# The causal mask of the heads as products over 64 rows, in a transformer kernel on one core

**Profiler page.** One profiled execution on the slowest core, in us unless ns is written; L12 is line 12 of the kernel. 1 busy time (PEld: TensorE's weight loads), 2 busy tenths in 40 slices (PEclk: granted clock), 3 DMA queues, 4 the chain that ended last, 5 costly groups with the idle time before them and its releaser, 6 DMA issues. The chain is left out here.

```text
span 845.0 us, 20974 instructions
## 1 busy us (share of the span) xinstructions
PE 736.2 (87%) x7594; PEld 527.8 (62%) x7594; DVE 629.1 (74%) x1291; ACT 561.1 (66%) x1551; POOL 516.2 (61%) x496
## 2 busy tenths in 40 slices
PE   4887678636999999999999999999999999999752
PEld 3656566533667766766676667667767667676541
DVE  1577766653766688689879877997898699789963
ACT  1466656633767766777777777777777777776633
POOL 3566653531655677666857775785667568666821
PEclk9998888778999999999999999999999999999965
DMA  7500000000798887877778878977787877788720
GB/s 189 127 1 1 0 2 0 1 0 18 146 152 142 146 146 140 145 143 137 144 139 149 148 143 138 153 139 147 141 142 141 145 146 143 151 139 157 136 50 23
DMA packets 360614, 94.00 MB, mean 111 GB/s; under 512 B 347584, under 2 KB 360384, under 8 KB 360512
## 3 DMA queue, kind: packets, MB, share of 16 engines
q1 hardware_dynamic: 357248, 90.57, 59.3%
q10 hardware_dynamic: 3264, 2.10, 0.8%
HBM read 6.63 MB, written 2.10 MB: 10 GB/s over the span
## 5 line engine op out<-in xcount | busy, mean ns | idle before, releaser
L1022 POOL TENSOR_TENSOR prob_hl<-prob,prob_hl 128x768 f16<-128x768 f32 (+1 forms) x192 | 347.4, 1809 | 203.3 <-DVE prob_hl L962 203.1
L933 ACT ACTIVATE prob<-wide,neg_max 128x128 f32<-128x128 f32 (+3 forms) x512 | 264.1, 524 | 157.7 <-DVE neg_max L974 157.6
L974 DVE TENSOR_REDUCE neg_max<-wide 128x2 f32<-128x256 f32 (+3 forms) x256 | 204.6, 820 | 111.7 <-PE wide L851 110.8
L846 PE MATMUL wide<-k_sb,q_sb 64*128 64x128 f32 (+3 forms) x1024 | 190.1, 469 | 0.9 <-ACT k_sb L828 0.8
L962 DVE CAST prob_hl<-prob 128x768 f16<-128x768 f32 (+1 forms) x192 | 155.0, 807 | 0.6 <-ACT prob L933 0.5
L871 PE MATMUL bank<-v_hi,prob_t 128*128 128x64 f16 x1280 | 133.1, 194 | 13.8 <-DMA prob_t<-prob_hl 12.2
L873 PE MATMUL bank<-v_hi,prob_t 128*128 128x64 f16 x1280 | 133.2, 194 | 0.0
L872 PE MATMUL bank<-v_lo,prob_t 128*128 128x64 f16 x1280 | 133.1, 193 | 0.0
L871 PEld LDWEIGHTS bank<-v_hi,prob_t 128*128 128x128 f16 x1280 | 115.8, 98 | 20.6 <-issue 13.7
L873 PEld LDWEIGHTS bank<-v_hi,prob_t 128*128 128x128 f16 x1280 | 114.5, 98 | 0.0
L872 PEld LDWEIGHTS bank<-v_lo,prob_t 128*128 128x128 f16 x1280 | 114.4, 98 | 0.0
(11 more groups left out here) (169 smaller groups left out, 1329.7 us busy)
## 6 DMA issues: line engine op xcount, KB each, us to landing
prob_t<-prob_hl SPq DMA_TRANSPOSE x384, 2.8
x_sb<-in_L_attn_a_in_features SPq DMA_DIRECT2D x8, 256.0 KB, 6.0
out_x<-x_done SPq DMA_DIRECT2D x8, 256.0 KB, 2.5
wq_a<-in_L_attn_a_w_q ACTq DMA_DIRECT2D x1, 512.0 KB, 5.2
wk_a<-in_L_attn_a_w_k ACTq DMA_DIRECT2D x1, 512.0 KB, 6.8
wo_a<-in_L_attn_a_w_o ACTq DMA_DIRECT2D x1, 512.0 KB, 7.5
wv_a<-in_L_attn_a_w_v ACTq DMA_DIRECT2D x1, 512.0 KB, 8.1
wq_b<-in_L_attn_b_Wq SPq DMA_DIRECT2D x1, 512.0 KB, 9.7
```

Of the source, the lines that this page charges most:

```text
L846: pe.matmul(dst[:, h, c:c + m], q[e, i * P:(i + 1) * P], k[e, 0:m], start=(i == UNIT_ROWS[u][0]), stop=False)
L933: last = act.activation(prob_2[s][:, at:at + m], score_banks(p, s)[:, h, c:c + m], ACT.Exp, bias=neg_max[p % 2][:, h, i:i + 1], accum_out= ...
L974: last = dve.tensor_reduce(neg_max[p % 2][:, :, i:i + 1], score_banks(p, s)[:, :, c:c + m], AX.X, ALU.max, negate=True)
L1022: pool.tensor_tensor(prob_hl[u][:, w:2 * w], prob_2[u][:, 0:w], prob_hl[u][:, 0:w], ALU.subtract)\
```

**Starting point.**

- median of 3 runs: 846.56 us (846.43 to 847.8)
- the profiled execution: 846.91 us, span 845.0 us
- PE busy: 736.2 us (87%)
- DVE busy: 629.1 us (74%)
- ACT busy: 561.1 us (66%)
- POOL busy: 516.2 us (61%)
- mean granted clock: 0.947

**Task.**

```python
# x: (8, 512, 128), H = 16 heads, E = 64
x = x + attn_a(layernorm(x)); x = x + ffn(layernorm(x))
# attn_b, on x = layernorm(x):
q = einsum('bsd,hde->bhse', x, Wq)        # k and v likewise
scores = einsum('bhse,bhte->bhst', q, k)
scores = where(causal, scores / sqrt(E), -inf)
out = einsum('bhst,bhte->bhse', softmax(scores), v)
y = x + heads(out) @ Wo
y = layernorm(y) * gamma + beta
# then x = x + ffn(layernorm(x))
```

**Patch.** The identity of 128 columns becomes `shift_bf`, 128 partitions by 256 columns, with a one at column p + 64 of partition p; its columns 64 to 191 are the identity of before, which the first attention still uses. `mask_bf` grows to 192 columns. In the heads each mask product over 128 rows becomes two over the 64 partitions of its own head: the first puts the mask for the upper 64 queries of a block over all 128 keys, the second that of the lower 64 queries over keys 64 to 127. The two heads' products alternate.

```diff
-        ident_bf = sb("ident_bf", [P, P], BF16)
-        mask_bf = sb("mask_bf", [P, P], BF16)
+        shift_bf = sb("shift_bf", [P, 2 * P], BF16)
+        mask_bf = sb("mask_bf", [P, P + E], BF16)
...
-                last = pe.matmul(dst[:, c:c + P], ident_bf[:, :], mask_bf[:, :], start=False,
+                last = pe.matmul(dst[:, c:c + P], shift_bf[:, E:E + P], mask_bf[:, 0:P], start=False,
                                  stop=(i == UNIT_ROWS[u][-1]))
...
-            for m in (ident, ident_bf):
-                pool.affine_select(out=m[:, :], in_=m[:, :], compare_op=ALU.not_equal, fill=1.0, base=0,
-                                   pattern=[[-1, P]], channel_multiplier=1).then_inc(sem("consts"), 1)
+            for m, n, base in ((ident, P, 0), (shift_bf, 2 * P, E)):
+                pool.affine_select(out=m[:, :], in_=m[:, :], compare_op=ALU.not_equal, fill=1.0, base=base,
+                                   pattern=[[-1, n]], channel_multiplier=1).then_inc(sem("consts"), 1)
...
-                               pattern=[[-1, P]], channel_multiplier=1).then_inc(sem("consts"), 1)
+                               pattern=[[-1, P + E]], channel_multiplier=1).then_inc(sem("consts"), 1)
...
             for i in UNIT_ROWS[u]:
                 c = PAIR_AT[i] + i * P
-                for h in range(2):
-                    last = pe.matmul(dst[:, h, c:c + P], ident_bf[:, :], mask_bf[:, :], start=False,
-                                     stop=(i == UNIT_ROWS[u][-1]))
+                done = i == UNIT_ROWS[u][-1]
+                for r in range(2):
+                    for h in range(2):
+                        e = slice(h * E, (h + 1) * E)
+                        place = slice((1 - r + h) * E, (1 - r + h) * E + P)
+                        last = pe.matmul(dst[:, h, c + r * E:c + P], shift_bf[e, place],
+                                         mask_bf[e, h * E:h * E + P - r * E], start=False, stop=done and r == 1)
             last.then_inc(sem(f"s{u}"), 1)
```

More of the change, by code:

```diff
@@ L219, in prepare_gpsimd @@
             pool.memset(ident[:, :], 0.0).then_inc(sem("const_0"), 1)
-            pool.memset(ident_bf[:, :], 0.0).then_inc(sem("const_0"), 1)
+            pool.memset(shift_bf[:, :], 0.0).then_inc(sem("const_0"), 1)
             pool.memset(mask_bf[:, :], 0.0).then_inc(sem("const_0"), 1)
```

**Forecast.** The prediction took TensorE to set the pace where the change acts. From 846.6 us it took 7.4 us saved and added 1.8 us for constants and longer transpose waits, giving 841.0 us, between 836.5 and 850.5.

**Effect.** Change in run time: -0.69%.

| | before | changed |
|---|---|---|
| median of 4 runs | 846.88 us (846.43 to 847.8) | 841.45 us (840.16 to 841.7) |
| the profiled execution | 846.91 us, span 845.0 us | 841.69 us, span 839.8 us |
| ratio to before, 95% interval | | 0.9931 (0.9914 to 0.9949) |
| first score product of the first and of the last unit | 203.00, 794.17 us | 203.21, 789.58 us |

The kernel is faster by 5.4 us, about 0.7 per cent. (The kernel before has one run more here than in the 846.56 us given above, hence 846.88.) The heads, from the first score product of their first unit to that of their last, went from 591.2 to 586.4 us, which is 4.8 of the 5.2 us between the two spans.

What follows compares the result with a forecast made beforehand.

Steps and rivals of the forecast that it cites:

- TensorE is the limit, so that its time comes back nearly in full: Heads: TensorE's records cover 89.10 and 89.31 of 90 us, so time cut from its stream returns nearly in full.
- The 8.5 us of waits for transposes: Heads: TensorE was said to wait only 8.5 us for transposed probabilities before the change.
- Side by side: Mask products: the two heads would stream together in their own row halves, 192 columns or 87 ns, as scores do.
- 29 ns a block, 7.4 us in all: Diagonal blocks: mask stream falls from 116 to 87 ns, saving 29 ns in each of 256 blocks, 7.4 us.
- 0.5 us for the larger constants: Kernel start: TensorE waits for larger constants, an estimated cost of about 0.5 us.
- 1.3 us given back in longer waits for the transposes: Heads: an estimated 1.3 us of the saving is lost as TensorE waits longer for transposes.
- The way to the slower side: Mask blocks: doubled loads and products don't overlap, 174 ns for 116, 14.8 us more, 861 us; chance of slower 0.21.

Runs made afterwards that it cites:

- the repeat: The changed kernel unaltered, run again on the chip of the next three runs: 840.28 us beside 846.51 us of the kernel before, ratio 0.9938.

**Why the prediction was right in direction and size, and where it was off.**

The main cause: TensorE sets the pace of the heads, and the change shortens its stream. A head's mask on a diagonal block streams 192 columns for 256, and the two heads' products run side by side, each in its own 64 rows. With the same four products a block spread over all 128 rows, so that nothing can stand side by side, the kernel took 855.9 us for 846.5; with the 64-row products kept but the lower half over all keys, so that a head streams 256 columns again, it took 844.8 us, which the noise does not separate from 846.5; with both it took 840.3 us on that chip and 841.5 us at first. Only the two together give a gain that is clear of the noise.

**TensorE is the limit, so that its time comes back nearly in full.** Right in kind, too high in size. The stream shortened by 0.11 us a pair of heads, 7.0 us, and 5.4 us arrived (6.2 us in the repeat, 5.7 us with 64 unused columns added to the mask tile; each has an interval 3 to 4 us wide). With the 128-row products the stream grew by 14.7 us, and the time by 9.4 us. So part of a change in the stream is lost either way: a tenth to a quarter by these medians on the way down, a good third on the way up. The 8.5 us of waits for transposes that the prediction called those over the heads cover 250 to 800 us only; over all of the heads they were 12.2 us.

**Side by side.** The prediction took this from the scores, whose four records of 384 columns took 0.85 us where 1.47 us was to be had one behind the other. Right, and it carried over from fp32 scores to bf16 masks. The Trainium skill says in TensorEngine Tiling (Array Packing), section Key Properties, that different tiles of the array can load weights and multiply in parallel. The traces agree: a block costs 57 ns more than before when the same four products go over all 128 rows, and 27 ns less when each head keeps to its 64.

**29 ns a block, 7.4 us in all.** Right: 30 ns in the units with one diagonal block and 25 ns a block in the unit with two, 7.0 us. The 1,024 weight loads that took the place of 512 cost nothing that shows: with the lower half over all keys they are 1,024 too, and the units end where they did before, within 0.01 us. A small cost was not foreseen: the step from the first to the second product with values is 40 ns behind 64-row masks, and 30 ns behind 128-row masks.

**0.5 us for the larger constants.** Not seen: the first score product of the heads stood at 203.00 us before and 203.21 us after, and between 202.5 and 205.5 us in the other profiles, those with the same constants among them, so no such term can be read.

**1.3 us given back in longer waits for the transposes.** This is the term that was mis-sized. Idle time before the first product with values, put down to the transposes, grew by 6.2 us, from 12.2 to 18.4, but not all of that is lost time. It counts from the end of the last mask record. In the two timelines of the result's unit that end lies 0.16 us behind the start of the first product with values before (511.35 + 0.29 against 511.48) and 0.07 us behind it after (508.74 + 0.25 against 508.92), so the same delay shows as about 0.1 us more idle time in each of some 27 waits. Counted from start to start, with each step held against the median of its kind (the same product at the same place in its unit) and only what exceeds that by over 0.1 us added up, the delays ahead of the products with values grew by 3.6 us, from 13.4 to 17.0. All such delays in the heads together grew by 2.4 us, from 19.2 to 21.6. 7.0 less 2.4 is 4.6 us, and the heads became 4.8 us shorter.

**841.0 us, and 841.45 us measured.** That close a hit is in part luck. The saving was 0.4 us smaller than forecast and the give-back 1.1 us larger (2.4 for 1.3), and both would have made the forecast too low. Against them stood the 0.5 us for the constants, of which nothing was seen, and 0.4 us by which the execution outside the heads became shorter (5.2 us in the span, 4.8 in the heads), which no term covers and no run explains. All of these are smaller than the spread of the changed kernel's own runs, 840.16 to 841.7 us.

**Why the waits grew.** Not because the transposes became slower. They did, from 2.8 to 3.2 us, but those unused columns, which move the tiles behind the mask by 128 bytes, made them 2.8 us again and left the wait at 18.1 us and the time at 841.25 us. The wait goes with the length of TensorE's stream instead: 11.4 us with the 128-row masks, though their transposes land after 3.1 us; 12.2 us before and 13.0 us with the lower half over all keys, where the stream has the length of before; 17.3 to 18.4 us in the four profiles with the short one. The start-to-start delays give the same order: 9.9 us, then 13.4 and 12.7, then 16.4 to 17.9. Slower transposes are not without effect where the stream is longer: with the tiles of the kernel before moved by 384 bytes through a larger mask tile, so that its transposes landed after 3.1 us, it waited 15.1 us (15.4 by the delays) and was 0.2 per cent slower. The work between scores and values (maxima, exponentials, two splits, two transposes) has not become shorter. What in it sets the next limit is an argument from the trace, not tested. One candidate is the issue of the transposes on SyncE. In the kernel before, the timeline of that queue (SPq) shows them at 1.2 us and at times 2.3 us each, with short gaps:

```profile
504.03 1.23 SPq L1037 DMA_TRANSPOSE prob_t<-prob_hl  x1
505.70 1.21 SPq L1040 DMA_TRANSPOSE prob_t<-prob_hl  x1
507.01 2.25 SPq L1037 DMA_TRANSPOSE prob_t<-prob_hl  x1
509.36 1.24 SPq L1040 DMA_TRANSPOSE prob_t<-prob_hl  x1
```

All 384 add up to 519 us, of the 597 us from the first to the last, and to 517 of 592 us in the changed kernel. The same queue also waited for the split of the exponentials on GpSimd, here in the kernel before (us, times, longest), so the engines ahead of it are not ruled out:

```profile
SPq L78 <- POOL prob_hl L1022: 27.1, 58, 1.2
```

**The way to the slower side.** The prediction priced products that do not overlap at 58 ns a block and 861 us. The stream of the 128-row products confirms the 58 ns (57 found), but the time was 855.9 us: the delays counted from start to start fell from 19.2 to 13.0 us as the stream grew, 14.7 less 6.2 is 8.5 us, and the heads became 8.8 us longer. The price was too high for the same reason as the gain.

**What to carry to other kernels.**

Where products over 64 rows already stand side by side, a small product over all 128 rows between them costs both halves; split it by rows and count the columns of one half only, as here, where 192 columns for 256 took about 27 ns off a block. Price a change in the stream of the busiest engine in full, then take off a part for the stalls of the next chain: here a tenth to a quarter went on the way down and a good third on the way up. Where a wait is read as idle time, look whether the records ahead of it still end at the same place. When a constant grows, look at the DMA rows of tiles that did not change.

**What the runs showed of the hardware that was not expected.**

The place of tiles in the on-chip memory changes the speed of DMA. With the tiles behind the mask moved by 384 bytes in each partition, in a kernel otherwise unchanged, the 384 transposes landed 3.1 us after issue for 2.8, the queue's share rose from 59.3 to 64.2 per cent at equal packets and bytes, and the kernel was 0.19 per cent slower (0.08 to 0.30). Moved by 512 bytes, in the changed kernel with the padded tile and in the one with the lower half over all keys, they landed after 2.8 us. All five profiles with a shift of 384 bytes, the one with the longer stream among them, show 3.1 or 3.2 us, and the three with none or 512 bytes 2.8 us. The Trainium skill states in DMA: Bandwidth & Descriptors, section How a descriptor splits into AXI transactions, that a descriptor that does not start on a multiple of 256 bytes has its first transaction start at the boundary below, and that the bytes ahead of its start still cost beats. The traces fit that so far as 512 bytes are harmless and 384 are not. That this rule is the cause is not shown: the tiles' own addresses were not read, and no other shift was tried.

A slower transfer does not have to cost time: the same slow-down cost 0.2 per cent in the kernel before and nothing that the intervals of about 0.2 per cent show in the changed one.
